# Where GpSimd waits among a group's eight gathers: for its own first four rows, or for the preceding group's scores

**Profile.** One profiled execution on the slowest core, in us unless ns is written; L12 is line 12 of the kernel. 1 busy time (PEld: TensorE's weight loads), 2 busy tenths in 40 slices (PEclk: granted clock), 3 DMA queues, 4 the chain that ended last, 5 costly groups with the idle time before them and its releaser, 6 DMA issues. The chain is left out here.

```text
span 6606.6 us, 95908 instructions
## 1 busy us (share of the span) xinstructions
PE 4609.4 (70%) x26265; PEld 3641.2 (55%) x26265; DVE 2838.3 (43%) x8881; ACT 2280.0 (35%) x5530; POOL 3808.0 (58%) x3904
## 2 busy tenths in 40 slices
PE   3488884567767767666567777777777777558886
PEld 2265553555655655555556666666666666435554
DVE  7886454233333323332354444444444444432114
ACT  3444444111112212122355555555555555320003
POOL 0377663666666656566356666666666666466663
PEclk6699996788888888887755555555555555579888
DMA  1233333211211112111222222222222222154442
GB/s 49 64 130 134 136 129 97 50 47 47 48 47 47 47 46 48 45 47 47 46 68 65 67 68 64 70 66 65 71 65 67 68 64 70 37 173 145 145 139 70
DMA packets 357095, 495.29 MB, mean 75 GB/s; under 512 B 198005, under 2 KB 256838, under 8 KB 345798
## 3 DMA queue, kind: packets, MB, share of 16 engines
q0 software_dynamic: 122368, 254.08, 15.3%
q1 hardware_dynamic: 232046, 237.13, 11.6%
q10 hardware_dynamic: 2400, 0.57, 0.0%
HBM read 400.97 MB, written 90.25 MB: 74 GB/s over the span
## 5 line engine op out<-in xcount | busy, mean ns | idle before, releaser
L3524 POOL DMA_INDIRECT rows_l<-table,idx_l x1568 | 1482.3, 945 | 955.2 <-issue 416.9
L3027 POOL DMA_INDIRECT rows_l<-table,idx_l x1344 | 1269.1, 944 | 831.5 <-issue 375.5
L1654 POOL DMA_INDIRECT rows_l<-table,row_idx x896 | 938.8, 1048 | 514.0 <-issue 251.5
L3801 PE MATMUL banks_l<-wrow_l,hot_l 128*128 128x136 f32 x3136 | 819.3, 442 | 125.1 <-issue 75.6
L3801 PEld LDWEIGHTS banks_l<-wrow_l,hot_l 128*128 128x128 f32 x3136 | 737.2, 332 | 235.4 <-issue 214.9
L3247 PE MATMUL ps_l<-hoty_l,rows_l 128*128 128x144 f32 x2688 | 501.5, 315 | 301.7 <-DMA rows_l<-table,idx_l 191.9
L3247 PEld LDWEIGHTS ps_l<-hoty_l,rows_l 128*128 128x128 f32 x2688 | 425.8, 207 | 508.3 <-DMA rows_l<-table,idx_l 291.1
L3263 PE MATMUL pm_l<-w_mix,agg_l 128*128 128x128 f32 x3024 | 498.3, 335 | 12.0 <-issue 11.7
L3865 ACT ACTIVATE apart_l<-iota,rel_s_l 128x128 bf16<-128x128 f32 x1568 | 497.3, 387 | 10.1
L3263 PEld LDWEIGHTS pm_l<-w_mix,agg_l 128*128 128x128 f32 x3024 | 483.7, 251 | 14.9 <-issue 14.7
L1909 PE MATMUL pa_l<-pieces_l,h_nodes 128*128 128x384 bf16 x2156 | 432.9, 337 | 55.4 <-issue 46.6
(11 more groups left out here) (604 smaller groups left out, 7813.5 us busy)
## 6 DMA issues: line engine op xcount, KB each, us to landing
eT_l<-in_edges_laid SPq DMA_DIRECT2D x196, 256.0 KB
rows_l<-table,idx_l POOLq DMA_INDIRECT x2912
counts_table<-x_nodes SPq DMA_DIRECT2D x22, 1568.0 KB
x_nodes<-counts_table SPq DMA_DIRECT2D x22, 1568.0 KB
counts_table<-h_nodes SPq DMA_DIRECT2D x21, 1568.0 KB
h_nodes<-counts_table SPq DMA_DIRECT2D x21, 1568.0 KB
rows_l<-table,row_idx POOLq DMA_INDIRECT x896
table<-h_nodes SPq DMA_DIRECT2D x21, 448.0 KB
```

What stands on the lines that cost most here:

```text
L1654: pool.indirect_dma_start(out=rows[:, slot, j, :], out_offset=None, in_=table, in_offset=bass.IndirectOffsetOnAxis(ap=what[:, j:j + 1], ax ...
L3027: pool.indirect_dma_start(out=rows[:, u, j, :], out_offset=None, in_=table, in_offset=bass.IndirectOffsetOnAxis(ap=idx[:, u, j:j + 1], axi ...
L3524: pool.indirect_dma_start(out=rows[:, u, j, :], out_offset=None, in_=table, in_offset=bass.IndirectOffsetOnAxis(ap=idx[:, u, j:j + 1], axi ...
L3801: last = nc.tensor.matmul(p_sum[:, 0:WROW], hot[:, s, j, :], wrow[:, s, j, :], start=(j == 0), stop=(j == J - 1))
```

**Timings so far.**

| | us |
|---|---|
| timed, median of 3 (lowest to highest) | 5527.97 (5527.89 to 5528.3) |
| span of the profiled execution | 6606.6 |
| first to last gather of the attention pass in the profile | 3291.7 to 5693.4 |
| TensorE clock granted from 4400 to 4700 us | 0.50 |

**Task.**

```python
h = (node_features @ W_node.T).reshape(num_nodes, H, HD)
e = (edge_features @ W_edge.T).reshape(num_edges, H, HD)
att = jnp.sum(jnp.concatenate([h[src], h[tgt], e], axis=-1) * a, axis=-1)
att = jnp.where(att > 0, att, 0.2 * att)
m = jnp.maximum(segment_max(att, tgt), 0.0)
ex = jnp.exp(att - m[tgt])
denom = segment_sum(ex, tgt) + (num_edges - deg)[:, None] * jnp.exp(-m)
h_prime = segment_sum((ex / denom[tgt])[:, :, None] * h[src], tgt)
```

**Patch.** The wait for the preceding group's scores ahead of j = 4 goes. Ahead of j = 5 GpSimd now waits until the group's own gathers j = 0 to 3 have landed. For that the landing semaphore of each buffer is split in two, one for each half, and those who waited for all eight (SyncE before it loads indices, VectorE before it adds the sources' part) wait for both. The wait for the transposed ends ahead of j = 7 stays.

```diff
-def load_next_indices(sp, sh, src, idx, idx_loaded, rows_loaded, t, rnd):
+def load_next_indices(sp, sh, src, idx, idx_loaded, first_loaded, rest_loaded, halves_seen, t, rnd):
     for u in range(U):
         at = ds(sp.snap(sh.first_edge(rnd, u)), GROUP)
-        sp.wait_ge(rows_loaded[u], (t + 1) * (J * DMA))
+        landed = sp.snap((t + 1) * (HALF * DMA))
+        sp.wait_ge(first_loaded[u], landed)
+        sp.sem_inc(halves_seen, 1)
+        sp.wait_ge(rest_loaded[u], landed)
         sp.dma_start(idx[:, u, :], src[at].rearrange("(p j) -> p j", j=J)).then_inc(idx_loaded[u], DMA)
...
@@ attention_pass, gpsimd
                         for j in range(J):
-                            if j == J // 2:
-                                pool.wait_ge(scored[(u - 1) % U], START + t + (1 if u else 0))
+                            if j == HALF + 1:
+                                pool.wait_ge(first_loaded[u], t * (HALF * DMA) + HALF * DMA)
                                 pool.sem_inc(paced, 1)
                             if j == J - 1:
                                 pool.wait_ge(ends_turned, START + t * U + u)
                                 pool.sem_inc(paced, 1)
                             pool.indirect_dma_start(
                                 out=rows[:, u, j, :], out_offset=None, in_=table,
                                 in_offset=bass.IndirectOffsetOnAxis(ap=idx[:, u, j:j + 1], axis=0),
-                            ).then_inc(rows_loaded[u], DMA)
+                            ).then_inc(first_loaded[u] if j < HALF else rest_loaded[u], DMA)
...
@@ attention_pass, vector, add_sources
-                dve.wait_ge(rows_loaded[g.u], (g.t + 1) * (J * DMA))
+                dve.wait_ge(first_loaded[g.u], (g.t + 1) * (HALF * DMA))
+                dve.wait_ge(rest_loaded[g.u], (g.t + 1) * (HALF * DMA))
```

More of the change, by code:

```diff
@@ L1366, in load_indices, with load_loop @@
                      .rearrange("(p j) -> p j", j=J)).then_inc(idx_loaded[u], DMA)
-def load_next_indices(sp, sh, src, idx, idx_loaded, rows_loaded, t, rnd):
+def load_next_indices(sp, sh, src, idx, idx_loaded, first_loaded, rest_loaded, halves_seen, t, rnd):
     for u in range(U):
         at = ds(sp.snap(sh.first_edge(rnd, u)), GROUP)
-        sp.wait_ge(rows_loaded[u], (t + 1) * (J * DMA))
+        landed = sp.snap((t + 1) * (HALF * DMA))
+        sp.wait_ge(first_loaded[u], landed)
+        sp.sem_inc(halves_seen, 1)
+        sp.wait_ge(rest_loaded[u], landed)
         sp.dma_start(idx[:, u, :], src[at].rearrange("(p j) -> p j", j=J)).then_inc(idx_loaded[u], DMA)
-def load_loop(sp, win, sh, src, idx, idx_loaded, rows_loaded, load_others):
+def load_loop(sp, win, sh, src, idx, idx_loaded, first_loaded, rest_loaded, halves_seen, load_others):
     load_indices(sp, sh, src, idx, idx_loaded, 0)
@@ L1384, in load_loop @@
             load_others(w, t, rnd)
-            load_next_indices(sp, sh, src, idx, idx_loaded, rows_loaded, t, rnd + 1)
+            load_next_indices(sp, sh, src, idx, idx_loaded, first_loaded, rest_loaded, halves_seen, t, rnd + 1)
         t = w * sh.rounds + (sh.rounds - 1)
         load_others(w, t, sh.rounds - 1)
-        load_next_indices(sp, sh, src, idx, idx_loaded, rows_loaded, t, 0)
+        load_next_indices(sp, sh, src, idx, idx_loaded, first_loaded, rest_loaded, halves_seen, t, 0)
     for u in range(U):
@@ L3452, in attention_pass @@
         idx_loaded = sems("idx_loaded", U)
-        rows_loaded = [sems_of.new_from_zero(f"rows_loaded{u}_l2") for u in range(U)]
+        first_loaded = [sems_of.new_from_zero(f"first_loaded{u}_l2") for u in range(U)]
+        rest_loaded = [sems_of.new_from_zero(f"rest_loaded{u}_l2") for u in range(U)]
+        halves_seen = sem("halves_seen")
         e_loaded = sems("e_loaded", U)
@@ L3503, in load_others @@
                                  ).then_inc(gate_loaded[u], DMA)
-            load_loop(sp, win, sh, src, idx, idx_loaded, rows_loaded, load_others)
+            load_loop(sp, win, sh, src, idx, idx_loaded, first_loaded, rest_loaded, halves_seen, load_others)
         @block.gpsimd
```

**Forecast.** Attention pass bound by a loop through GpSimd's pauses; 1.25 us gained in each of 196 groups, 245 us of profile, about 205 us of device time, three quarters counted, 153 us: 5375 us, range 5290 to 5610.

**After the run.** Slower: a run takes 2.6% more time than it did.

The changed kernel takes 5674.24 us (median of 4, 5670.68 to 5677.53) against 5528.14 us (median of 4): 146.1 us slower, ratio 1.0264 with a 95% interval of 1.025 to 1.0279.

The account below looks back on a forecast made before the run.

Parts of the forecast that it names:

- A group takes its eight gathers and the pauses between them: Attention pass, mid-pass: eight gathers need 9.99 us and the pause 2.19 us, in a group of 12.18 us.
- A loop through GpSimd's pauses: Attention pass: this loop was said to bound the pass, at 12.18 us a group.
- TensorE's own loop: Attention pass: TensorE's loop, from 4602.06 to about 4612.5, takes 10.4 us and allows a group of 10.93 us.
- The wait for the preceding group's scores costs 2.19 us a group: GpSimd's wait ahead of j = 4 costs 2.19 us a group; the change takes it away.
- Device time is 0.837 of the profile's time: Whole gain: 245 us of the profile was scaled by 0.837 to about 205 us of device time.
- The new pause costs 0.94 us: Ahead of j = 5: sixth gather starts 2.50 us after j = 3 ends, instead of about 1.56; group 10.93 us.
- The strongest way to slower: Held signals pass only with no gather in flight; new 0.94 us adds 154 us, for 5682 us; slower overall 0.32.

**Why the prediction was wrong.**

The main cause: the change puts a pause into a stream of gathers that sets the pace of the attention pass and had no pause before. GpSimd needs 1.25 us for a gather, eight of them 9.99 us, and a second profile of the kernel before shows 10.09 us a group. In the changed kernel the sixth gather waits for the landing of the first four and idles 1.05 us instead of the usual 0.30 us. That is 206.3 us of idle time in 196 groups, less 196 x 0.30 us, or 147.5 us; the measured loss is 146.1 us. With the same wait one gather later, where the rows have landed in time, the kernel took 5528.08 us, as before. With the wait for the scores put back and the new wait kept, it took 5680.47 us.

Point by point:

- **A group takes its eight gathers and the pauses between them: right. A loop through GpSimd's pauses sets the pace: wrong.** In the second profile of the kernel before there is no such pause, and the gathers alone come to within 0.1 us of the group. In the changed kernel all but the whole of GpSimd's new idle time shows in the measured time. TensorE's own loop, put at 10.4 us from the first profile, was no floor either, as a group takes 10.09 us.
- **The wait for the preceding group's scores costs 2.19 us a group: wrong, and this is the step that failed.** The prediction took a group of 12.18 us, with its stop, from the one profile of the kernel before and held it, scaled, to be what timed runs do. In the second profile of the same kernel that wait ended 39 idle times, 18.0 us in all; one took 6.4 us, the others were as short as an ordinary issue. With no wait at all in mid-group the kernel took 5530.39 us, so there was nothing to gain.
- **Device time is 0.837 of the profile's time: wrong.** Scaled like that, the first profile's group becomes 10.19 us, close to the 10.09 us of the second profile, but its parts come out wrong: 8.36 us of gathers and 1.83 us of stop, where the second profile has all of it in gathers. The excess lay in stops, not in longer gathers: a gather is recorded with 945 ns on average in the first profile and with 950 ns in the second. The second profile of the same kernel is 1064.7 us shorter; the attention pass holds 424.5 us of that and the tensor pass, which the change doesn't touch, 390.9 us. The profiles of the changed kernel and the second one of before need no factor at all (5668.9 us of span and 5670.68 us for the first; 5541.9 and 5543.67 us for the second).
- **The new pause costs 0.94 us and a group then takes 10.93 us: nearly right.** The pause measured 0.75 us (1.05 less 0.30) and the group 10.81 us, first to last gather over 196 groups. The terms for the changed kernel held; those for the kernel before did not.
- **The strongest way to slower, 5682 us, if TensorE's signals come through only when no gather is in flight: near in size by luck, wrong in mechanism.** The new pause did come on top and took nothing away, but no wait put down to "remote" shows in the trace behind 5674 us; the wait that the change took away was simply free. The size came out because two errors offset each other: a pause of 0.94 us, scaled by 0.837, is 0.79 us, beside the 0.75 us measured.

The Trainium skill, "Perfetto Trace Analysis", section "DMA Instruction — SWDGE (GPSIMD)", says that the recorded end of such a DMA is the end of descriptor writing, not of the data's movement. The trace agrees: the gathers of the changed kernel are recorded with 0.94 us and land 2.5 us after their start (median of those whose landing is recorded).

The landing alone would hardly stop the stream, as the sixth gather would start 2.50 us after the fourth anyway. But in the 98 groups whose trace records the fourth gather's landing, the sixth started 0.78 us after it. From the start of the fourth to that of the sixth it took 3.28 us on average over all groups: more than two gathers (2.50 us), less than three (3.75 us). So the wait costs about 0.75 us two gathers later and nothing three gathers later. What fills the 0.78 us isn't shown.

The Trainium skill, "Runtime: NRT & Kernel Launch", section "The ~15µs preamble/postamble breakdown", gives a gap of about 6.2 us between a profile's total and the reported time, the same for every kernel. The spans here run from the first to the last instruction and are not that total, so no run here shows that gap. The first profile of before was 1079 us above the timed median; by that sentence, too, this was no ordinary gap.

Two warnings stood in the first profile. Its span exceeded the timed median by 19.5%. And VectorE idled 4.8 us for scores whose last matmul was recorded as done by then; it had such waits, put down to "remote", in 144 of the 196 groups. A consumer that stays idle long after its producer's end is a reason to doubt that this execution is like the timed ones. What made the engines wait in that execution stays open: its own time isn't on record, and no run here produced it again. TensorE's granted clock in its attention pass was lower too (0.51 from 3300 to 3800 us, against 0.63 in the second profile); whether as a cause or an effect isn't shown.

**What to carry to other kernels.**

Before a wait is priced from a profile, compare the profile's span with the timed runs; where they differ as here, by a fifth, don't scale, but take another profile of the same code and look for stops that it doesn't have. Where one engine's issue stream paces a stage, a wait in it is free only if its event is past when the stream gets there: count the time to landing and from landing to the next start in issues, here 2.5 and 0.8 us, so three gathers (3 x 1.25 us) and not two.

**What the runs showed of the hardware.**

The pause goes with a lower clock of TensorE: over whole executions the mean granted clock was 0.768 to 0.773 in the eight timed executions on record with the new wait ahead of the sixth gather, and 0.791 to 0.799 in the 57 on record without it. From 3300 to 3800 us it was 0.63 in the second profile of the kernel before and 0.57 in the changed kernel, at nearly the same busy time (375.83 and 379.41 us of 500). Both are means over stretches at 1.2 and at 2.4 GHz. GpSimd's added idle time alone accounts for the loss of time; the lower clock wasn't tested by itself.
